# Products of zeros on TensorE around the distances and between the units of the deformable stage, written to banks that the next lot takes

## The edit

`keep_busy` gets the bank as an argument. It is now also called with 4 products before the first distances, with 3 before each of the units 2 to 8 of the first step, and with 3 after the edge distances, all into bank 5, whose offsets have been copied out. Inside the steps, after some units, `fill` waits until the pair of banks that the next lot or group will take is free and writes 1 to 3 products of zeros into its first bank: 11 in step 0, 3 in step 1, 2 in step 2. Together that is 28 products outside the steps and 16 in them.

```diff
+IDLE_BEFORE, IDLE_BETWEEN = 4, 3
+FILL_AT = ({0: 2, 1: 2, 3: 1, 4: 1, 5: 1, 6: 1, 8: 3}, {0: 2, 8: 1}, {0: 2})
 IDLE_BANK, IDLE_AT_START = 7, 8
...
-            def keep_busy(n):
-
+            def keep_busy(n, at=IDLE_BANK):
 
                 for _ in range(n):
-                    pe.matmul(psum[:, IDLE_BANK, 0:TERMS * PAIR_W], zeros[:, 0:P], zeros[:], start=True, stop=True)
+                    pe.matmul(psum[:, at, 0:TERMS * PAIR_W], zeros[:, 0:P], zeros[:], start=True, stop=True)
...
+            def fill(s, n):
+
+                following = next(((LOT, SET_IN_STEP[of], LOTS_AT[m][0]) if m in LOTS_AT else (GROUP, of, GROUPS_AT[m][0])
+                                  for of, m in ((s, n + 1), (s + 1, 0)) if (m in LOTS_AT or m in GROUPS_AT) and of < STEPS - 1), None)
+                if following:
+                    pair_free(*following)
+                    keep_busy(FILL_AT[s][n], pair_at(*following))
+
             def step(s):
 
                 for n in range(UNITS):
@@
                     for g in GROUPS_AT.get(n, []):
                         sample_group(s, g)
+                    if n in FILL_AT[s]:
+                        fill(s, n)
...
+            pe.wait_ge(excess_done, 1)
+            keep_busy(IDLE_BEFORE, OFF_BANKS[0])
             pe.wait_ge(sel_in, 16 * 4)
             pe.wait_ge(offs_in[0], OFFS_LOADS)
             settled(pe)
@@
             turn_windows(1, 2)
             for n in range(2, UNITS):
+                keep_busy(IDLE_BETWEEN, OFF_BANKS[0])
                 distances(0, n)
             edge_distances()
+            keep_busy(IDLE_BETWEEN, OFF_BANKS[0])
```

## The computation

```python
def gn(v):                       # group norm, 32 groups, no scale or shift
    ...

x = x + unet(gn(x), weights)     # 3x3 and 1x1 convolutions, two halvings, two transposed convolutions
x = x + deform(gn(x), w_off, b_off, w_def)

def deform(x, w_off, b_off, w_def):          # x is (2, 64, 128, 128)
    offsets = conv3x3(x, w_off) + b_off      # 2 * 9 channels: dy and dx of each tap
    for k in range(9):
        py = h - 1 + k // 3 + dy[k]
        px = w - 1 + k % 3 + dx[k]
        val[k] = bilinear(x, py, px)         # zero outside the image
    return sum(w_def[:, :, k] @ val[k] for k in range(9))
```

## Where the time went without the edit

| what | value |
|---|---|
| time, median of 3 | 411.26 us (410.09 to 412.16) |
| the profiled execution, its own time | 411.31 us |
| its span | 409.4 us |
| PE busy | 356.6 us, 87% |
| DVE busy | 289.9 us, 71% |
| ACT busy | 167.0 us, 41% |
| chain that ended last | PE 73%, DVE 12%, ACT 5%, issue 5%, DMA 4% |

### Its profile

One profiled execution on the slowest core, in us unless ns is written; L12 is line 12 of the kernel. 1 busy time (PEld: TensorE's weight loads), 2 busy tenths in 40 slices (PEclk: granted clock), 3 DMA queues, 4 the chain that ended last, 5 costly groups with the idle time before them and its releaser, 6 DMA issues.

```text
span 409.4 us, 12956 instructions; the slowest of 8 cores (404.4 to 409.4 us)
## 1 busy us (share of the span) xinstructions
PE 356.6 (87%) x5748; PEld 266.6 (65%) x5748; DVE 289.9 (71%) x398; ACT 167.0 (41%) x231; POOL 83.0 (20%) x78
## 2 busy tenths in 40 slices
PE   0478999999999999999999998877996587798993
PEld 0355677777856775578877888763543376776793
DVE  1689976669999666684325877939696689598750
ACT  1053334315324343253314444213573848486920
POOL 0459922040007000500400000700001113060000
PEclk9998999999999999999999999999999558699999
DMA  7820063000000000029000000200014100001012
GB/s 196 265 86 2 0 192 131 2 2 2 2 2 2 2 2 2 2 86 303 25 2 2 3 2 3 67 2 2 2 40 115 43 3 3 3 3 27 4 29 61
DMA packets 13266, 17.63 MB, mean 43 GB/s; under 512 B 9626, under 2 KB 11002, under 8 KB 12184
## 3 DMA queue, kind: packets, MB, share of 16 engines
q1 hardware_dynamic: 12232, 15.38, 12.9%
q10 hardware_dynamic: 976, 1.38, 1.2%
HBM read 14.18 MB, written 1.49 MB: 38 GB/s over the span
## 4 chain that ended last, share of the span: by engine, by line
PE 73%; DVE 12%; ACT 5%; issue 5%; DMA 4%; SPq 0%; DVEq 0%; ACTq 0%
PE psum L975 38%; PE psum L1103 8%; PE psum L1038 4%; DMA x_raw<-x 4%; PE psum L1085 3%; ACT dist L1849 3%; PE psum L1304 3%; DVE terms L2006 3%; PE psum L1463 3%; PE psum L1276 3%; PE psum L1528 2%; DVE hat L2261 2%; DVE dist L2247 2%; PE psum L1312 2%; PE psum L1210 1%
## 5 line engine op out<-in xcount | busy, mean ns | idle before, releaser
L975 PE MATMUL psum<-terms,u 64*64 64x512 f32 (+2 forms) x1792 | 168.3, 528 | 4.6 <-ACT seam L1650 2.8
L975 PEld LDWEIGHTS psum<-terms,u 64*64 64x64 f32 x1792 | 113.4, 134 | 49.8 <-issue 32.1
L1849 ACT ACTIVATE dist<-psum 128x1024 f32<-128x1024 f32 x36 | 36.7, 1032 | 14.1 <-PE psum L1429 12.5
L2012 DVE TENSOR_TENSOR psum<-mid,psum 128x1024 f32<-128x1024 f32 x16 | 19.6, 1228 | 32.3 <-PE psum L975 32.3
L2006 DVE TENSOR_TENSOR terms<-xm 128x1024 f32<-128x1024 f32 x32 | 40.3, 1349 | 0.1
L2006 DVE TENSOR_TENSOR terms<-sm 128x1024 f32<-128x1024 f32 x32 | 37.9, 1243 | 0.0
L1667 ACT ACTIVATE sm<-psum 128x1024 f32<-128x1024 f32 x16 | 19.2, 1200 | 41.5 <-PE psum L975 41.5
L1673 ACT ACTIVATE xm<-xm 128x2048 f32<-128x2048 f32 x8 | 15.4, 1924 | 49.8 <-DVE xm L2023 49.8
L1103 PE MATMUL psum<-half_terms,u 64*64 64x256 f32 (+1 forms) x576 | 34.8, 374 | 0.5 <-ACT half_cross L1718 0.5
L1103 PEld LDWEIGHTS psum<-half_terms,u 64*64 64x64 f32 x576 | 29.1, 133 | 4.3 <-issue 3.0
L2247 DVE TENSOR_SCALAR dist<-dist 128x2048 f32<-128x2048 f32 (+1 forms) x20 | 24.7, 1237 | 9.3 <-ACT dist L1849 9.1
(11 more groups left out here) (185 smaller groups left out, 501.5 us busy)
## 6 DMA issues: line engine op xcount, KB each, us to landing
raw<-x SPq DMA_DIRECT2D x4, 1024.0 KB, 12.6
x_raw<-x SPq DMA_DIRECT2D x3, 1024.0 KB, 12.7
w3s<-w SPq DMA_DIRECT2D x1, 2304.0 KB, 10.8
x1t<-own_raw SPq DMA_DIRECT2D x16, 64.0 KB, 2.2
w4s<-w ACTq DMA_DIRECT2D x1, 864.0 KB, 5.3
x_raw<-x SPq DMA_DIRECT2D x1, 768.0 KB, 16.9
out<-outt SPq DMA_DIRECT2D x12, 64.0 KB, 2.3
woffs<-woff SPq DMA_DIRECT2D x1, 576.0 KB, 11.6
```

Of the source, the lines that this page charges most:

```text
L975: mm = pe.matmul(to[out_part, region, PAIR_W * k:PAIR_W * (k + n_rows)], u4[part, i, v, ky, :], of, start=start, stop=not start, skip_grou ...
L1849: act.activation(dist_at(s, (n,)).rearrange("p n b a f -> p (n b) (a f)"), psum[:, at:at + 2, :], ACT.Abs).then_inc(dist_abs, 1)
L2012: dve.tensor_tensor(odd_banks(n), m2, m3, ALU.subtract).then_inc(minus_made, 1)
```

## Forecast, written ahead of the run

TensorE was taken to wait for ScalarE and VectorE from 315 us, but to hold the others up at half speed at 353 us. -4 + 1.4 + 1.5 + 0.7 + 0.8, less 1 us for stalls, gave 410.6 us, range 406.5 to 414.5.

## Measured

Change in run time: +2.5%.

The kernel takes 420.31 us (median) instead of 410.74: a ratio of 1.0247, 95% interval 1.0211 to 1.0282. It is slower by 9.6 us. The profiled execution took 422.73 us, with spans of 415.5 to 420.9 us on the eight cores. A ratio and its interval here come from the fast executions alone and not from the two medians; one of the five of the changed kernel took 473.7 us, with one die at a lower clock.

The account below looks back on a forecast made before the run.

Parts of the forecast that it names:

- The products would hold the full clock: First distances and steps 0 and 1: products of zeros keep TensorE at full clock through most of 315 to 357 us.
- That the full clock gives back about 4 us: Lots of steps 0 and 1, 1.9 us each; distances, edges and weighing 1.5 more: about 5, of which 4 on the path.
- Three products between the distances cost 1.4 us: First distances: a unit takes 1.56 us where ScalarE needs 1.02; up to 3.8 us over seven units, 1.4 after hiding.
- The four in front fit into a gap of 1.5 us: Before the first distances: four products at 0.379 us each at full clock fit a 1.5 us gap.
- The products in the steps cost about 3 us: Step 0 between lots 1.5 us, before the edge samples about 0.7, start of step 1 0.76; the rest hidden.
- 1 us off, as products would overlap TensorE's stalls between the edge samples: Edge samples: TensorE stalls there without any wait; products in front may overlap that stall, so 1 us was taken off.
- The other side, 415 us, if the clock falls in the copy wait: 1.7 us window copy wait: clock falls, a product costs up to 0.796 us, TensorE paces some first distances; kernel 415 us.

## Afterwards

### Why the prediction was wrong

Time is told here by the stages of the deformable part: the first distances, which stand alone, then steps 0 to 3; in a step, a lot is 48 small matmuls that turn image rows into windows. The main cause of the 9.6 us, and just under half of it, is TensorE's own time in the three products before each unit of the first distances: a unit came every 1.84 us, where ScalarE, which takes its results, needs 1.02. That stage took 20.3 us instead of 15.6, 4.7 us of the 10.8 between the two profiled executions. The next share is 2.9 us in step 2, where TensorE's pauses at every 256th instruction went from nothing to 2.6 us. With the products outside the steps alone the stage of the distances took 20.2, with one product instead of three 16.2 (and the whole kernel 413.67 us against 419.18), and with all products made small 16.3.

The prediction said 410.6 us, within 406.5 to 414.5, as a sum of about 4 us gained from the clock, about 4.4 us paid for the products, and 1 us taken off for stalls that products would overlap. Step by step:

- **The products would hold the full clock.** Right, but for one stretch. The slices granted 5 to 8 tenths before have 8 or more. The clock still fell to 0.53 from 318 to 320 us on core 3, behind the 1.69 us wait for a copy of windows, and the lot there took 1.56 us as before and the three products behind it 2.49 instead of 1.56. The Trainium skill ("TensorE: Matmul & The Clock Gate", Part 1) says that the gate passes half the pulses when the engine has been less busy and all when it is busy; the granted clock of these rows agrees. It doesn't where the filler was small: in a run with six 64x64 products before each unit and none in the steps, in place of the large ones, the clock stayed at 0.50 over 10.6 us in which TensorE was busy throughout.
- **That the full clock gives back about 4 us.** This step failed. The nearest the runs come to it is steps 0 and 1 with the products inside the steps, once without the ones outside (clock 0.91, 45.0 us) and once with them (0.99, 42.7 us): 2.3 us, and other places of the pauses are in that too. With the products outside alone the clock fell again in the steps (mean 0.88 against 0.84 before) and they gave 0.5 us. I had added up the durations of lots (0.93 instead of 1.56 us) and let four fifths of the savings reach the end; the first distances became slower although their mean clock went from 0.60 to 0.95, because TensorE's added work was larger than what its speed saved.
- **Three products between the distances cost 1.4 us.** This step failed too, and it is the term that was mis-sized most: it was 4.7 us, with what the full clock gave there already taken off. A product is two matmul records, and 0.379 us is one record, so I took three products for 1.14 us where they took 1.56. The line had said so: 16 products of zeros had 32 records. A unit came every 1.84 us where I had 1.56, and I had let all but 1.4 us of the excess be hidden by the other engines. But in four of the intervals between ScalarE's first distances, 0.9 us each before, nothing hid it, and they became 1.3 to 1.8. The most, 2.1 us in the mean, came at the first call, part of it at half clock.
- **The four in front fit into a gap of 1.5 us.** They took 1.99 us, and as the first distances wait for the offsets to land, what they cost depends on when that is. In the changed kernel the offsets landed 1.7 us later than before (19.1 us after the norm's last statistic instead of 17.4), and on six of eight cores the products were done by then: the stage took 1.8 us more, most of it the landing. It took 1.7 us more also with no product ahead of it. Where the offsets landed early, at 17.1 us in the run with one product before each unit, the four delayed the distances by 1.1 us.
- **The products in the steps cost about 3 us.** Too low. With them alone steps 0 and 1 took 3.9 us more and step 2 0.8, with the whole kernel at 416.76 us. The waits for banks are a small part: without any product, waits alone, the kernel took 412.98 us, and steps 0 and 1 0.9 us more. In the whole change steps 0 and 1 took 1.6 us more net.
- **1 us off, as products would overlap TensorE's stalls between the edge samples.** This step failed as well. The stall at the edge samples did shrink, from 1.4 to 0.5 us in the mean of the cores, but others came: all stalls at every 256th instruction together, over the last 84 us, grew from 2.8 to 5.4 us. The 186 added instructions move them to other matmuls, some of which VectorE waits for; in steps 0 and 1 the faster clock may have added to them, which no run separates. Step 2 shows it apart from everything else: it took 18.0 us before the change, 19.5 with 184 instructions more ahead of the steps (in two runs, with the instructions in different places, 19.45 and 19.48), and 18.0 again with 256 more (also in two runs), though that is more work. So of the 2.9 us that step 2 lost, about 1.5 are what moving the places does with nothing else changed in the steps; the rest isn't split between the products there and the other places that they bring.
- **The other side, 415 us, if the clock falls in the copy wait.** The clock did fall there. On three of the eight cores the first call of three products still had the full clock, and ScalarE's third distances came 3.2 us after its second; on the other five it was 4.2 to 4.9. That is 0.9 us of the 4.7, so the mechanism was real and the loss didn't need it.

The costs of the parts don't add up: outside the steps alone 7.8 us by the medians of their session, inside alone 5.4, together 9.6. Each moves the pauses in its own way, and in the steps each works at the clock that the other has left.

Two things stay open. The stretch from the norm to the first distances was 18.1 us before the change and with the waits alone, but 18.9 to 20.3 in all other runs, also where nothing had been added ahead of it. It ends with the landing of the offsets; why that is later, and whether in every execution, one profile of each doesn't tell. And for steps 0 and 1, the products' own time and moved pauses weren't separated, as small products weren't free.

### What to carry to other kernels

Price filler work by its full start-to-start pitch in the trace: count the records of one call, and compare the pitch of the whole unit with the pace of the engine that takes its results. Filler between units is free only up to that pace, and at the clock that it then has: one product (a unit every 0.97 us) fitted under ScalarE's 1.02 us at the full clock but not at half (1.72 us), and three (1.84 us) didn't fit at all. In a stretch of hundreds of small matmuls, ask first whether TensorE waits for instructions there: step 2 had the full clock before and after, and it had 2.6 us of such pauses after. And any edit ahead of it, even a harmless one, changes where the pauses fall. So compare against a control that adds a multiple of 256 instructions, stage by stage behind the place where they stand, as the added instructions take time themselves.

### What the runs showed of the hardware

- TensorE pauses without a wait at number 187 of 256 of its instructions, at some of these places, in stretches of short ones. The pauses were 0.4 to 2.8 us and ended 1.2 to 1.6 us after a 16 KB transfer of the instruction queue had landed. Two pauses in a row in step 2 show the pace: the ends at 383.46 and 387.25 us are 3.8 us apart, for 256 instructions. The Trainium skill ("Runtime: NRT & Kernel Launch", Instruction fetch mechanics) says that instructions are refilled in blocks of 16 KiB, 256 instructions, and that crossing a block is "mostly hidden". The spacing agrees with these traces; the hiding doesn't hold here, and the measurement decides: 2.8 us of pauses in the last 84 us of the kernel before, up to 9.2 in one run.
- Shifting everything by 256 instructions gives back the time of step 2, a stage of 18 us, to the hundredth in its mean (17.99 and 17.99 us against 17.99), and shifting by 184 doesn't (19.45 and 19.48).
- The granted clock stayed at 0.50 for 10.6 us in which the profile shows TensorE busy throughout, with 64x64 products of zeros and the distances between them.
- A product of 64x64 f32 zeros with 64 columns that stands alone costs 0.12 us a record at half clock (ten in 1.27 us), where 48 such records in four parts of the array take 1.56 us, 0.03 each.
